# A decoder layer: the attention prologue in another order, and attention slots padded to a fixed place in instruction blocks

**Profile.** The page is one execution under the profiler, slowest core; times in us unless marked ns, Lnnn a source line. Parts: engine busy times, 40 slices in busy tenths (PEclk is TensorE's granted clock), DMA queues, the critical chain, the costliest instruction groups (busy, mean ns, idle before and its releaser), DMA issues.

```text
span 812.5 us, 25443 instructions
## 1 busy us (share of the span) xinstructions
PE 661.3 (81%) x9669; PEld 563.1 (69%) x9669; DVE 552.2 (68%) x1666; ACT 449.5 (55%) x1665; POOL 420.9 (52%) x385
## 2 busy tenths in 40 slices
PE   1566899999999987889998678973888499699980
PEld 0354678888888876777886556752676499699760
DVE  3676688888888876767776447999647266378422
ACT  2345677787787775767677645541653144244420
POOL 1263666676667666665666141114057772355274
PEclk9995889999999999999999999996878699899995
DMA  9950000000000000000000240000011254355322
GB/s 272 269 160 2 2 4 3 3 3 4 3 3 4 3 2 3 2 3 2 4 3 4 87 122 1 0 0 1 1 37 49 90 170 127 88 138 159 112 79 61
DMA packets 58610, 42.23 MB, mean 52 GB/s; under 512 B 5882, under 2 KB 53762, under 8 KB 58500
## 3 DMA queue, kind: packets, MB, share of 16 engines
q1 hardware_dynamic: 53952, 31.17, 13.4%
q0 software_dynamic: 4096, 8.40, 3.6%
q10 hardware_dynamic: 452, 1.13, 0.4%
HBM read 22.59 MB, written 18.09 MB: 50 GB/s over the span
## 4 chain that ended last, share of the span: by engine, by line
PE 60%; DVE 14%; issue 9%; POOL 8%; ACT 6%; DMA 3%; DVEq 0%; POOLq 0%; SPq 0%; ACTq 0%
PE banks L1228 7%; PE banks L1271 5%; PE banks L1532 5%; PE banks L1243 5%; PE banks L1283 5%; PE banks L1182 4%; POOL x_rows L482 4%; POOL arena_c L499 4%; PE banks L1184 3%; PE banks L1183 3%; PE banks L1251 3%; PE banks L1516 3%; PE banks L1291 3%; PE banks L1527 2%; ACT arena_b L551 2%
## 5 line engine op out<-in xcount | busy, mean ns | idle before, releaser
L416 POOL TENSOR_TENSOR arena_a<-arena_a 128x1024 f32<-128x1024 f32 x64 | 152.5, 2384 | 47.6 <-DVE arena_a L827 47.6
L551 ACT ACTIVATE arena_b<-banks,negmax 128x128 f32<-128x128 f32 (+1 forms) x512 | 168.7, 367 | 4.9 <-DVE negmax L843 4.9
L827 DVE TENSOR_TENSOR arena_a<-banks,tabs 128x1024 f32<-128x1024 f32 x128 | 150.9, 1216 | 9.3 <-PE banks L1184 6.9
L422 POOL TENSOR_TENSOR arena_b<-arena_b,rsums 128x384 f32<-128x384 f32 x128 | 103.5, 830 | 92.8 <-DVE rsums L853 92.8
L551 ACT ACTIVATION_READ_ACCUMULATOR arena_b<-banks,negmax 128x1 f32 x512 | 120.0, 234 | 0.0
L561 ACT ACTIVATE arena_b<-banks 128x384 f32<-128x384 f32 x128 | 56.7, 500 | 88.7 <-PE banks L1271 88.4
L499 POOL DMA_INDIRECT arena_c<-y_rows,dest x64 | 60.6, 948 | 67.5 <-DMA y_rows<-arena_a 41.3
L482 POOL DMA_INDIRECT x_rows<-arena_c,dest x64 | 62.4, 975 | 56.9 <-DVE dest L1068 37.7
L838 DVE TENSOR_TENSOR banks<-banks,mask_h 128x256 f32<-128x256 f32 x128 | 53.9, 421 | 43.9 <-PE banks L1251 43.8
L703 ACT ACTIVATE arena_a<-banks 128x256 f32<-128x256 f32 x90 | 34.6, 385 | 85.6 <-PE banks L1532 65.9
L1228 PE MATMUL banks<-wo_sb,arena_c 128*128 128x128 f32 x512 | 64.7, 279 | 5.9 <-ACT arena_c L569 2.7
(11 more groups left out here) (206 smaller groups left out, 1615.7 us busy)
## 6 DMA issues: line engine op xcount, KB each, us to landing
x_rows<-zeros SPq DMA_DIRECT2D x2, 2880.0 KB, 14.3
arena_a<-x_rows SPq DMA_DIRECT2D x30, 192.0 KB, 2.7
y_rows<-arena_a SPq DMA_DIRECT2D x30, 192.0 KB
xs<-in_x SPq DMA_DIRECT2D x4, 512.0 KB, 8.0
arena_b<-in_w SPq DMA_DIRECT2D x1, 2048.0 KB, 8.6
out_x<-xs SPq DMA_DIRECT2D x8, 256.0 KB, 2.4
x_rows<-arena_c,dest POOLq DMA_INDIRECT x64, 2.2
arena_c<-y_rows,dest POOLq DMA_INDIRECT x64, 2.6
```

The source lines that it names most:

```text
L416: nc.gpsimd.tensor_tensor(qkT[:, s % 2, a], parts[:, m % 2, 0], parts[:, m % 2, 1], ALU.add).then_inc(rope_done, 1)
L422: nc.gpsimd.tensor_tensor(blocks, blocks, rsums[:, t % 2, a].unsqueeze(2).broadcast_to([P, BLOCKS, HT]), ALU.mult)\
L551: last = nc.scalar.activation(probs[:, t % 2, a, stretch(n)], bank(S_BANK + a)[:, stretch(n)], ACT.Exp, bias=negmax[:, a, n:n + 1], accum_ ...
L827: nc.vector.tensor_tensor(parts[:, m % 2].rearrange("p u h (n t) -> p (u h) n t", t=2 * T)[:, two], raw.unsqueeze(1).broadcast_to([P, 2, G ...
```

**Timings so far.**

| | us |
|---|---|
| median of 3 runs (lowest, highest) | 812.19 (808.79, 819.37) |
| the profiled execution, its own time | 814.33 |
| its span | 812.5 |
| TensorE busy in matmuls | 661.3 (81%) |
| VectorE / ScalarE / GpSimd busy | 552.2 / 449.5 / 420.9 |
| chain that ended last: TensorE, VectorE, issue, GpSimd | 60%, 14%, 9%, 8% |
| mean granted clock of TensorE | 0.931 |

**Reference program.**

```python
x = x + attn(layernorm(x), wq, bq, wk, bk, wv, bv, wo, bo)
x = x + xattn(layernorm(x), ctx, ctx, xwq, xwk, xwv, xwo)
x = x + ffn(layernorm(x), router_w, rms_w, w1, w2, rms_w_s, w1_s, w2_s)

def attn(x, ...):                      # H, DK = 16, 64
    q = heads(x @ wq.T + bq); k = heads(x @ wk.T + bk); v = heads(x @ wv.T + bv)
    q, k = rope(q, k)
    p = softmax(causal(q @ k.T) / sqrt(DK))
    return merge(p @ v) @ wo.T + bo
```

**Change tried.** Loads: the first piece of x leads the queue, and the other pieces go ahead of the value and output weights. The folded query and key weights get a place of their own, so the biases are loaded at once. The first normalisations, transposes and splits come ahead of the key weights' high part and the tables. The statistics of the later sequences move from slots -1 to 1 to slot -2 and take fewer instructions. The value weights are turned in slot 0 (before: slot -2), and the values of step t are made in slot t (before: slot t - 2), with two buffers for four. One sequence fewer is turned ahead. From slot 1 on, TensorE's slot begins with `addr_align`, which pads the instruction stream to a fixed place modulo 256 instructions. The weighing waits for the last quarter of the probabilities only ahead of the matmuls that read it.

```diff
-XN_AHEAD = QUADS + AHEAD
+XN_AHEAD = QUADS + 1
+FETCH = 256
+SPLIT_AT = 186
...
+            load_x(0)
             spread_last(0, wqT)
             sp.dma_start(cst[:], consts[:, 0:4 * P]).then_inc(c_loaded, 16)
-            load_x(0)
             spread_last(1, wkT)
+            for n in range(1, X_PIECES):
+                load_x(n)
             sp.dma_start(wv_raw, wv.rearrange("(c p) e -> p c e", p=P)).then_inc(vo_loaded, 16)
             sp.dma_start(wo_sb[:], woT.rearrange("(c p) o -> p c o", p=P)).then_inc(vo_loaded, 16)
-            for n in range(1, X_PIECES):
-                load_x(n)
             sp.dma_start(dft[:], consts[:, 4 * P:6 * P]).then_inc(x_consts, 16)
             sp.dma_start(same_head[:], consts[:, 6 * P:7 * P]).then_inc(x_consts, 16)
             sp.dma_start(pos_c[:], consts[:, 7 * P:7 * P + 1 + 2 * RP]).then_inc(x_consts, 16)
...
             act.dma_start(wk_raw, wkT).then_inc(qk_loaded[1], 16)
             act.dma_start(bv_rows[:], bv.rearrange("(c p) -> c p", p=P)).then_inc(bv_loaded, 16)
             act.dma_start(out_bias[:], bo.unsqueeze(0).broadcast_to([P, E])).then_inc(b_loaded, 16)
-            for a, bias in enumerate((bq, bk)):
-
-                act.wait_ge(qk_loaded[a], 16 * 2)
-                act.dma_start(stage[E - 1:E, a, :], bias.unsqueeze(0)).then_inc(bias_loaded[a], 16)
-
-            for a in range(2):
+
+            def high_part(a):
+
                 act.wait_ge(qk_folded, a + 1)
                 act.wait_ge(bias_loaded[a], 16)
-                nc.scalar.activation(wqk_hi[:, a], stage[:, a].rearrange("p (j f r) -> p j r f", j=QUADS, r=2), ACT.Copy)\
+                nc.scalar.activation(wqk_hi[:, a], folded[:, a].rearrange("p (j f r) -> p j r f", j=QUADS, r=2), ACT.Copy)\
                     .then_inc(hi_ready, 1)
+
+            def normalise(b):
+
+                if b >= 2:
+                    act.wait_ge(xn_turned, b - 1)
+                nc.scalar.activation(xn[:, b % 2], xs[:, b * E:(b + 1) * E], ACT.Identity,
+                                     bias=shift[:, b:b + 1], scale=rstd[:, b:b + 1]).then_inc(xn_ready, 1)
 
             act.wait_ge(var_ready, 1)
             nc.scalar.activation(tmp_v[:, 0:XB], tmp_v[:, 0:XB], ACT.Sqrt).then_inc(std_ready, 1)
+            high_part(0)
+            act.wait_ge(ln1_ready, 1)
+            for b in range(G):
+                normalise(b)
+            high_part(1)
             act.wait_ge(tabs_turned, 1)
             tables, turned = tabs[:].rearrange("p a u h t -> p (a u h) t"), bank(QK_BANK, 2).rearrange("p (n t) -> p n t", t=T)
             nc.scalar.activation(tables[:, :, 0:T], turned, ACT.Copy)
             nc.scalar.activation(tables[:, :, T:2 * T].rearrange("p n (u t) -> p n u t", u=2),
                                  turned.rearrange("p n (u t) -> p n u t", u=2)[:, :, ::-1], ACT.Copy).then_inc(tabs_ready, 1)
 
-            def normalise(b):
-
-                if b >= 2:
-                    act.wait_ge(xn_turned, b - 1)
-                nc.scalar.activation(xn[:, b % 2], xs[:, b * E:(b + 1) * E], ACT.Identity,
-                                     bias=shift[:, b:b + 1], scale=rstd[:, b:b + 1]).then_inc(xn_ready, 1)
-
             def copy_v(s):
                 for n in range(2):
                     act.wait_ge(v_made, 2 * s + n + 1)
-                    nc.scalar.activation(v[:, s % 4, 2 * n:2 * n + 2].rearrange("p n f -> p (n f)"), bank(EVEN + n), ACT.Copy)\
+                    nc.scalar.activation(v[:, s % 2, 2 * n:2 * n + 2].rearrange("p n f -> p (n f)"), bank(EVEN + n), ACT.Copy)\
                         .then_inc(v_ready, 1)
 
             def exponentials(t, a, first=0, end=G):
...
             def slot(t):
-                if t == -AHEAD:
-
-                    act.wait_ge(wv_turned, 1)
-                    nc.scalar.activation(wv_hi, bank(EVEN, 2), ACT.Copy).then_inc(hi_ready, 1)
-                if t + AHEAD < STEPS:
-                    copy_v(t + AHEAD)
+                if 0 < t < STEPS:
+                    copy_v(t)
                 if 0 <= t - 1 < STEPS:
                     exponentials(t - 1, 3)
-                if t == 1:
+                if t == 1 - AHEAD:
                     act.wait_ge(var_ready, 2)
                     nc.scalar.activation(tmp_v[:, XB:], tmp_v[:, XB:], ACT.Sqrt).then_inc(std_ready, 1)
                     act.wait_ge(ln1_ready, 2)
-                if t + XN_AHEAD + 1 < B:
+                if -AHEAD < t and t + XN_AHEAD + 1 < B:
                     normalise(t + XN_AHEAD + 1)
                 if 0 <= t - 1 < STEPS:
                     copy_probs(t - 1, 0)
...
+                if t == 0:
+
+                    act.wait_ge(wv_turned, 1)
+                    nc.scalar.activation(wv_hi, bank(EVEN, 2), ACT.Copy).then_inc(hi_ready, 1)
                 if 0 <= t < STEPS:
                     exponentials(t, 2)
-
-            act.wait_ge(ln1_ready, 1)
-            for b in range(G + 1):
-                normalise(b)
+                if t == 0:
+                    copy_v(t)
+
+            normalise(G)
             for t in range(-AHEAD, STEPS + 1):
                 slot(t)
 
...
 
-            rows = slice(0, E - 1)
-            for a in range(2):
+            def fold_qk(a):
+
+                rows = slice(0, E - 1)
                 dve.wait_ge(qk_loaded[a], 16 * 2)
-                nc.vector.tensor_tensor(stage[rows, a], stage[rows, a], last_w[rows, a], ALU.subtract).then_inc(qk_folded, 1)
+                nc.vector.tensor_tensor(folded[rows, a], stage[rows, a], last_w[rows, a], ALU.subtract).then_inc(qk_folded, 1)
+
+            def low_part(a):
+
+                dve.wait_ge(hi_ready, a + 1)
+                nc.vector.tensor_tensor(wqk_lo[:, a], folded[:, a].rearrange("p (j f r) -> p j r f", j=QUADS, r=2),
+                                        wqk_hi[:, a].bitcast(F32), ALU.subtract).then_inc(lo_ready, 1)
 
             def sequences_stats(b):
 
...
                 then(nc.vector.reciprocal(rstd[:, b], tmp_v[:, b]))
-                nc.vector.scalar_tensor_tensor(shift[:, b], mean[:, b], -1.0, rstd[:, b], ALU.mult, ALU.mult).then_inc(ln1_ready, 1)
-
+                nc.vector.scalar_tensor_tensor(shift[:, b], mean[:, b], -0.5, rstd[:, b], ALU.mult, ALU.mult).then_inc(ln1_ready, 1)
+
+            fold_qk(0)
             dve.wait_ge(std_ready, 1)
             ln1_scales(first)
-            for a in range(2):
-                dve.wait_ge(hi_ready, a + 1)
-                nc.vector.tensor_tensor(wqk_lo[:, a], stage[:, a].rearrange("p (j f r) -> p j r f", j=QUADS, r=2),
-                                        wqk_hi[:, a].bitcast(F32), ALU.subtract).then_inc(lo_ready, 1)
+            low_part(0)
 
             def split_xnT(b):
 
...
                 dve.wait_ge(xnT_step, b + 1)
                 nc.vector.tensor_tensor(lo, src, hi.bitcast(F32), ALU.subtract).then_inc(xnT_ready, 1)
 
+            dve.wait_ge(ones_set, 2)
+            for b in range(G):
+                split_xnT(b)
+            fold_qk(1)
             dve.wait_ge(c_loaded, 16)
             for half in range(2):
                 rows = slice(half * HT, (half + 1) * HT)
                 nc.vector.tensor_copy(mask_h[rows, :], mask_f[rows, half * HT:(half + 1) * HT]).then_inc(mask_set, 1)
             dve.wait_ge(mask_set, 2)
-            dve.wait_ge(ones_set, 2)
-            for b in range(G):
-                split_xnT(b)
+            low_part(1)
 
             def fold_wv():
 
...
 
             def slot(t):
-                if 0 <= t + 1 < STEPS:
+                if 0 < t and t + 1 < STEPS:
                     rotate(t + 1, 1, 0)
                     rotate(t + 1, 1, 1)
-                if t == -1:
-                    dve.wait_ge(hi_ready, 3)
-                    nc.vector.tensor_tensor(wv_lo, bank(EVEN, 2), wv_hi.bitcast(F32), ALU.subtract).then_inc(lo_ready, 1)
                 if 0 <= t - OP_LAG < B:
                     add_heads(t - OP_LAG)
-                if t + XN_AHEAD < B:
+                if 0 <= t and t + XN_AHEAD < B:
                     split_xnT(t + XN_AHEAD)
                 if 0 <= t - 1 < STEPS:
                     invert_sums(t - 1, 2)
                 if 0 <= t < STEPS:
                     find_max(t, 0)
                     find_max(t, 1)
-                if t == X_PIECES - 3:
-                    sequences_stats(slice((t + 2) * XB, (t + 3) * XB))
-                    variances(rest)
-                    dve.wait_ge(std_ready, 2)
-                    ln1_scales(rest)
                 if t + AHEAD < STEPS:
                     rotate(t + AHEAD, 0, 0)
                     rotate(t + AHEAD, 0, 1)
+                if t < 0:
+                    rotate(t + AHEAD, 1, 0)
+                    rotate(t + AHEAD, 1, 1)
                 if t == -AHEAD:
+                    sequences_stats(rest)
+                    variances(rest)
+                if t == 1 - AHEAD:
+                    dve.wait_ge(std_ready, 2)
+                    ln1_scales(rest)
+                    split_xnT(t + XN_AHEAD)
```

(111 more changed lines are left out.)

**Effect.** Faster: a run takes 2.5% less time than it did.

| | before | after |
|---|---|---|
| median us (lowest, highest) | 813.24 (808.79, 819.37) | 790.69 (788.76, 793.45) |
| ratio of the two, 95% interval | | 0.9748 [0.9702, 0.9793] |
| span of the profiled execution | 812.5 | 791.7 |
| attention ends (first matmul of the next part) | 472.01 | 449.78 |
| mean granted clock of TensorE | 0.931 | 0.924 |

The kernel is 22.5 us faster (the median of before now includes a fourth run, which moved it from 812.19). The gain lies in attention: that stage ends 22.2 us earlier, and what follows takes 341.9 us for 340.4. From the page of the kernel after: busy time by engine, then the clock and the costliest groups.

A forecast was written before the change was run, and what follows sets the result against it. The prediction took TensorE to set attention's pace, with 32 slots and no gap mid-stage. From 812 us it took 17 for the start and 15 for gaps, added 2 for padding: 782 us, range 768 to 797.

The forecast's parts named there:

- The start of attention: Prologue and slots 0 and 1: x first, key weights later, value weights in slot 0; slot 2 opens 20 us earlier, net 17.
- Gaps at block boundaries: Attention scores, 292 to 376 us: a fixed instruction block causes seven gaps of about 2.1 us; holding the boundary mid-score saves 15.
- Padding hides behind TensorE's work and costs at most 2 us: Attention slots: some nine padding instructions a slot hide behind the array, at most 2 us in all.
- The end: Slots 30 and 31: the two value projections moved later, 12 matmuls each, return about 3 us.
- The sum: Whole kernel: 812 - 17 (start) - 15 (gaps) + 2 (padding) = 782 us; code after attention left unsized.

**Why the prediction was right in its time and wrong in its parts.**

I predicted 782 us, 768 to 797; measured were 790.69. The main cause of the outcome is the new order of the prologue and of the values, not the padding. With the order alone the kernel took 800.09 us for 814.27, ratio 0.9806 [0.9753, 0.9860]. The relaxed wait ahead of the weighing brings a further 5 to 8 us: with the strict wait put back the changed kernel took 798.32 for 790.69. The padding brings next to nothing on top: without it the changed kernel took 792.34, and the padding alone on the kernel before gave a ratio of 0.9950 [0.9904, 0.9997]. That the time came out near the forecast is in part luck, as the last point shows.

- **The start of attention: right mechanism, right size in the end, wrong place.** The forecast was that x at the head of the loads starts attention earlier, 17 us in the end. I expected the first projection at 18 to 20 us; it was 19.10. The first scores I expected near 36; they came at 38.7. In the chain that ended last, the statistics of the later sequences (4.65 us on VectorE) stand ahead of the rotation that they wait for. I gave slots 0 and 1 about 13 us each. Slot 0 takes 18.3 us even without padding, because the value weights' high part (1.03 us), low part (1.24 us) and the values themselves now follow each other in it. Slot 1 falls from 21.9 to 13.4 us with the order alone; in the kernel before, ScalarE stood idle in it for 8.62 us until the statistics were done. That moving them did it is read from this wait, and no run moved them alone. I forecast slot 2 20 us earlier and 3 us lost again at the end, 17 net. With the order alone slot 2 has its scores 15.0 us earlier (70.29 for 85.31), slot 6 16.7, and attention ends 17.6 us earlier (454.42 for 472.01). Of these, 1.9 us are block crossings that cost it less between slots 12 and 28; the order itself gave 15.7.
- **Gaps at block boundaries: right.** I forecast that the gaps of 1.9 us from 292 us on are crossings of a fixed block of instructions, seven at 2.1 us, 15 us, and that the middle of the scores is a place without a gap. From slot 19 to slot 28 the changed kernel is 16.3 us faster, of which the relaxed wait has 1.8 (9 x 0.2). With the boundary held near the end of the scores, every slot from 5 to 30 has a gap of 1.6 to 2.2 us, 51.4 us in 29 gaps up to 460 us, and the kernel took 849.18 us (one run). In four traces, 54 such gaps stand at the same place modulo 256 instructions of TensorE's queue. Over a steady slot the seven cost 1.5 to 2.3 us each and an eighth 0.8, near the forecast.
- **Padding hides behind TensorE's work and costs at most 2 us: this step failed.** I took the nine instructions of a steady slot for all slots. Those (ten in the trace) do hide: padded and unpadded steady slots both last 11.6 us. But slots 1 to 4 are 33 instructions shorter, for want of an output projection, so that slots 2 to 5 begin with 43 padding instructions; slot 1 begins with 104 and slot 31 with 41. One takes 74 ns of TensorE's queue (104 in 7.76 us), and what outlasts the matmuls still queued is a gap: 5.17, 1.48, 1.57, 1.41, 1.72 and 2.61 us, 14 us in all. That is what the padding gives back of the 14.5 us that it saves in the middle. With those of slot 1 moved into idle time of TensorE, the kernel took 784.27 us, 6.4 less (8.1 less than without any padding), and slot 1 had its scores at 57.07 us for 63.35.
- **Why the table of stretches misleads.** Slot 0 has its scores 11.9 us earlier in the changed kernel, but slot 1 has them at 63.35 us, before at 63.45, as if the earlier start were lost. More than half of it, 6.6 us, is lost to the padding: without it they come at 56.80. The rest goes to the work on the value weights, which moved into slot 0.
- **The relaxed wait: left out of my sum.** The weighing now waits for the last quarter of the probabilities only ahead of the matmuls that read it. I did not cost it. It makes a steady slot 11.6 us for 11.8.
- **The end: too dear.** I expected 3 us to be lost in the last slots, for the values that moved there. From slot 28 to the end of attention the changed kernel takes 2.3 us more than the kernel before, but 2.61 us of that stretch are the padding of slot 31; with the order alone it is 1.0 us (62.06 for 61.08).
- **The sum.** I had -17 -15 +2. By the traces the parts are about -15.7 (order), -14.5 (gaps), +14 (padding), -5 (relaxed wait) and +1.4 after attention: -19.8, where the two profiled spans differ by 20.8. The time fell into the range by luck: an unforeseen cost of 12 us met an unforeseen gain of 5 to 8.

**What to carry to other kernels.**

A gap that moves on by the same number of instructions from one unrolled step to the next is likely the crossing of a block boundary; holding it where the engine works slowly removes it. But count the padding of each step, not only of the regular one, and put the large first one where the engine waits anyway. When a change joins several parts, run each alone: the stretches of a joint trace put one part's cost on another's account.

**What the runs showed of the hardware.**

- A block boundary of 256 instructions costs TensorE nothing in the middle of the scores and 1.5 to 2.2 us near their end, where the 256 instructions of a block run off in about 2.1 us (128 matmuls). It goes on 1.3 to 1.4 us after the packet of the instruction queue has landed (slots 19 to 23 of the kernel before). At half clock the same crossing costs less: in slot 1 without padding 0.96 us at half clock, and 1.50 at full clock in the kernel with the order alone.
- A padding instruction takes about 74 ns of TensorE's queue (104 in 7.76 us, 43 in 3.11, ten in 0.66). It costs time only beyond the matmuls still queued: 104 leave a gap of 5.17 us, 43 one of 1.4 to 1.7 us, and ten leave none.
- The clock was at half ahead of the large gap and stayed there for long behind it. The granted clock, in windows of the kernel after: the whole stretch at half clock, the gap, and the slot behind it (columns: us, then busy us of each engine, the clock, the DMA share, GB/s):

```profile
50.80:67.90 17.10, 10.34 (x160) 9.40 (x160) 4.15 (x11) 4.56 (x14) 4.33 (x4) 0.50 0.01 2
54.00:58.00 4.00, 0.00 (x0) 0.00 (x0) 0.00 (x0) 0.00 (x0) 0.00 (x0) 0.50 0.02 4
61.00:68.00 7.00, 5.41 (x139) 4.71 (x138) 2.33 (x9) 2.86 (x12) 4.33 (x4) 0.51 0.01 2
```

  The clock fell at 50.8 us, just behind a wait of 2.37 us that ended at 50.51; the gap begins only at 53.21. At half clock, 1.2 GHz for 2.4, the first half of the scores takes 2.02 us. Without padding it took 1.16 us in the same slot. This is part of why moving the 104 instructions won 6.3 us in the trace and not the 5.17 of the gap: from its first values to its scores slot 1 takes 4.97 us in the kernel after, and 4.12 with the padding moved. With the padding alone on the kernel before, the clock was 0.81 in the mean over the gap of slot 31 (430.0 to 434.6 us) and 0.50 in the 3.9 us behind it.
